# Keys of the first batch projected first, and the steps behind the attention set closer together

### What does this kernel compute?

```python
# x, ctx: (8, 256, 256); 16 heads of 16; 8 experts of width 1024, 2 taken per token
def attention(q, kv):                      # q = layernorm(x), kv = ctx
    qh, kh, vh = (heads(t @ W.T + b) for t, W, b in ((q, Wq, bq), (kv, Wk, bk), (kv, Wv, bv)))
    attn = softmax(einsum('bhqd,bhkd->bhqk', qh, kh) * 16 ** -0.5)
    return merge(attn @ vh) @ Wo.T + bo
x = x + attention(layernorm(x), ctx)
t = layernorm(x)
probs = softmax(t @ Wr.T); top_v, top_i = top_k(probs, 2); top_v /= sum(top_v)
for e in range(8):
    w_e = sum(where(top_i == e, top_v, 0))
    x = x + (gelu(t @ W1[e].T + b1[e]) @ W2[e].T + b2[e]) * w_e
```

### What was edited?

New step numbers pull the work behind the values closer together (the last step of a batch is 69, not 83) and put the transposed scores 14 steps behind the scores. The small results share banks of the values. The second normalisation writes into the buffer of the residual and not in place. Keys and values of the first batch are projected ahead of its queries. The chunks of the last two experts start in the last batch, ordered by when their room comes free. Constants are made in pieces, later, and inputs that are needed late are loaded later. The padding stores wait for the ends of the regions and no longer for the whole table.

```diff
-FIRST, LAST = -52, H * (B - 1) + 86
-LAG_ST = 15
+FIRST, LAST = -52, H * (B - 1) + 72
+LAG_ST = 14
 X_IN, LN1, ROOT1, NORM1, XT, XT_OUT = -52, (-48, -46), -45, (-42, -40), -37, -35
 Q, Q_OUT, Q_SPLIT, Q_STORE, Q_BACK = (-27, -26), -25, -24, -21, -15
 CTX_IN, K, K_OUT, K_SPLIT, K_STORE, K_BACK = -33, (-23, -22), -21, -19, -15, -11
 V_MM, V_OUT = (-19, -18), -17
 MAXT, MROW = (9, 17), (10, 18)
-PV, SUMMED, TURN, EVEN = (20, 24, 28, 32), (21, 25, 29, 33), (23, 27, 31, 35), (25, 29, 33, 37)
-OT, OT_OUT, X1, X1_ADD, X1_STORE = 39, 40, (49, 50), 51, 52
-RES_IN, RES_BIAS = 36, 48
-LN2, ROOT2, NORM2, SPLIT = (52, 54), 55, (57, 58), 59
-ROWT, ROWT_OUT, LOGIT, TOP, HOT, GAP_EXP = 63, 64, 69, (70, 71), 72, 73
-RANK, PLACE, WEIGHT, SCATTER = 74, (75, 76), (78, 79), (80, 81, 82, 83)
+PV, SUMMED, TURN, EVEN = (19, 23, 27, 31), (20, 24, 28, 32), (22, 26, 30, 34), (24, 28, 32, 36)
+OT, OT_OUT, X1, X1_ADD, X1_STORE = 37, 38, (40, 41), 42, 43
+RES_IN, RES_BIAS = 34, 38
+LN2, ROOT2, NORM2, SPLIT = (42, 43), 44, (45, 46), 47
+ROWT, ROWT_OUT, LOGIT, TOP, HOT, GAP_EXP = 50, 51, 53, (54, 55), 56, 56
+WEIGHT, RANK, PLACE, SCATTER = (58, 59), 61, (62, 63), (66, 67, 68, 69)
+K_FIRST, K_OUT_FIRST, K_SPLIT_FIRST, K_STORE_FIRST, K_BACK_FIRST = (-50, -49), -39, -38, -34, -28
+V_FIRST, V_OUT_FIRST = (-25, -24), -23
+Q_OUT_FIRST, Q_SPLIT_FIRST, Q_STORE_FIRST, Q_BACK_FIRST, CTX_SECOND = -28, -30, -27, -21, -22
+WARM = 5
 PR, VR, XB, ROUTE = 8, 4, 6, 11
-W_HIGH = [-18 + 4 * n for n in range(NCH * PRE)] + [H * (B - 1) + 36 + 4 * n for n in range(NCH * (E - PRE))]
-W_LOAD = [g - 6 for g in W_HIGH]
+CHUNKS = [(e, c) for e in range(PRE) for c in range(NCH)]
+CHUNKS += [(PRE, 3), (PRE + 1, 0), (PRE + 1, 1), (PRE, 0), (PRE, 1), (PRE + 1, 2), (PRE, 2), (PRE + 1, 3)]
+QSLOT = [(b + 1) % 3 for b in range(B)]
+W_HIGH = [-33, -31, -13, -12] + [6 + 4 * n for n in range(NCH * PRE - 4)]
+W_HIGH += [H * (B - 1) + at for at in (-10, 10, 14, 18, 22, 26, 34, 38)]
+W_LOAD = [-44, -43, -26, -25] + [g - 6 for g in W_HIGH[4:]]
...
-        xn2 = x1
+        xn2 = x_res
...
+        maxT_at = bank[4][0:16, 0:P]
+        rank_at = bank[5][:, 0:3 * E]
+        logit_at = bank[5][:, 0:JT * E]
...
+            if own is not None and g in (own, offset + H * whose):
+                return whose if g == own else None
...
-        bank_uses = {6: [("maxT0", MAXT[0], s_maxT_read, 2, 1), ("maxT1", MAXT[1], s_maxT_read, 2, 2), ("oT", OT, s_oT_read, 1, 1),
-                         ("rowT", ROWT, s_rowT_read, 1, 1), ("logit", LOGIT, s_logit_read, 1, 1), ("xT", XT, s_xT_read, 1, 1)],
-                     7: [("q", Q[0], s_q_read, 1, 1), ("x1", X1[0], s_x1_read, 1, 1), ("k", K[0], s_k_read, 1, 1),
-                         ("v", V_MM[0], s_v_out, 1, 1)]}
+        def staged(n, like):
+
+            return stage[:, n % 2, :] if len(like.shape) == 2 else stage[:, n % 2, :].rearrange("p (m w) -> p m w", w=C)
+
+
+
+        bank_uses = {4: [("values0", PV[0], s_o_read, 4, 1), ("values2", PV[2], s_o_read, 4, 3),
+                         ("maxT0", MAXT[0], s_maxT_read, 2, 1), ("maxT1", MAXT[1], s_maxT_read, 2, 2)],
+                     5: [("values1", PV[1], s_o_read, 4, 2), ("values3", PV[3], s_o_read, 4, 4),
+                         ("logit", LOGIT, s_logit_read, 1, 1), ("rank", RANK, s_rank_read, 1, 1)],
+                     6: [("oT", OT, s_oT_read, 1, 1), ("x1", X1[0], s_x1_read, 1, 1),
+                         ("rowT", ROWT, s_rowT_read, 1, 1), ("xT", XT, s_xT_read, 1, 1)],
+                     7: [("q", Q[0], s_q_read, 1, 1), ("k", K[0], s_k_read, 1, 1), ("v", V_MM[0], s_v_out, 1, 1)]}
+        first_use = {"k": K_FIRST[0], "v": V_FIRST[0]}
...
+            sp.dma_start(wq[:, :, :], wqT.rearrange("(k p) c -> p k c", p=P)).then_inc(s_wq_in, 16)
             sp.dma_start(wv[:, :, :], wvT.rearrange("(k p) c -> p k c", p=P)).then_inc(s_wv_in, 16)
-            sp.dma_start(wq[:, :, :], wqT.rearrange("(k p) c -> p k c", p=P)).then_inc(s_wq_in, 16)
-            sp.dma_start(wo[:, :, :], woT.rearrange("(k p) c -> p k c", p=P)).then_inc(s_wo_in, 16)
-            sp.dma_start(bo_bc[:, :], bo.partition_broadcast(P)).then_inc(s_bo_in, 16)
-            sp.dma_start(wr32[:, :, :], wrT.rearrange("(k p) e -> p k e", p=P)).then_inc(s_wr_in, 16)
-            sp.dma_start(b1_s[:, :], b1).then_inc(s_b1_in, 16)
-
-            sp.wait_ge(s_pad_made, 2)
-            sp.dma_start(routed[E * REG:E * REG + P, :], pad[:, :]).then_inc(s_pad_out, 16)
-            sp.dma_start(out[TOK:TOK + P, :], pad[:, 0:C]).then_inc(s_acc_pad_out, 16)
-
-            def load_weights(e, c):
-
-                n = NCH * e + c
+
+            def load_late_inputs():
+
+                sp.dma_start(wo[:, :, :], woT.rearrange("(k p) c -> p k c", p=P)).then_inc(s_wo_in, 16)
+                sp.dma_start(bo_bc[:, :], bo.partition_broadcast(P)).then_inc(s_bo_in, 16)
+                sp.dma_start(wr32[:, :, :], wrT.rearrange("(k p) e -> p k e", p=P)).then_inc(s_wr_in, 16)
+                sp.dma_start(b1_s[:, :], b1).then_inc(s_b1_in, 16)
...
                 if (b := batch_at(g, RES_IN)) is not None:
                     if b > 0:
-                        sp.wait_ge(s_x1_read, b)
+                        sp.wait_ge(s_row_parts, b)
...
-                    if n == NCH * PRE:
-                        sp.wait_ge(s_st_mm, H * B)
-                    if n == NCH * (PRE + 1):
-                        sp.wait_ge(s_pv_mm, 4 * B)
-                    load_weights(n // NCH, n % NCH)
+                    load_weights(n)
+                if g == XT:
+                    load_late_inputs()
+                if g == H:
+                    sp.wait_ge(s_pad_made, 2)
+                    sp.dma_start(routed[E * REG:E * REG + P, :], pad[:, :]).then_inc(s_pad_out, 16)
+                    sp.dma_start(out[TOK:TOK + P, :], pad[:, 0:C]).then_inc(s_acc_pad_out, 16)
...
-            sp.wait_ge(s_table, 3)
+            sp.wait_ge(s_pad_at, 1)
             sp.wait_ge(s_pad_out, 16)
             for e in range(0, E, 2):
                 row = sp.value_load(pad_at[0:1, e:e + 1], min_val=0, max_val=E * REG - P)
                 sp.dma_start(routed[ds(row, P), :], pad[:, :]).then_inc(s_pad_out, 16)
             sp.wait_ge(s_pad_out, 16 * (E + 1))
+            sp.wait_ge(s_table, 2)
...
-            pe.wait_ge(s_consts, 4)
+            pe.wait_ge(s_pad_zero, 1)
+            for n in range(WARM):
+                mm(bank[0][:, 0:2 * P], pad[:, 0:P], pad[:, 0:2 * P], start=True, stop=True)
+            pe.wait_ge(s_ident, 2)
...
-                if (b := batch_at(g, Q_OUT)) is not None:
+                if (b := batch_at(g, Q_OUT, Q_OUT_FIRST)) is not None:
                     act.wait_ge(s_q_mm, 2 * (b + 1))
-                    act.wait_ge(s_bqkv_in, 16)
-                    if b > 0:
-                        act.wait_ge(s_k_split, 2 * b)
+                    act.wait_ge(s_k_split, 2 * max(b, 1))
                     heads_T("q", 0).then_inc(s_q_read, 1)
-                if (b := batch_at(g, K_OUT)) is not None:
+                if (b := batch_at(g, K_OUT, K_OUT_FIRST)) is not None:
                     act.wait_ge(s_k_mm, 2 * (b + 1))
-                    act.wait_ge(s_q_split, 2 * (b + 1))
+                    if b > 0:
+                        act.wait_ge(s_q_split, 2 * (b + 1))
+                    else:
+                        act.wait_ge(s_bqkv_in, 16)
                     heads_T("k", KC).then_inc(s_k_read, 1)
...
-                        act.wait_ge(s_x1_out, 16 * (b + 1))
...
+                    e, c = CHUNKS[n]
+                    act.wait_ge(s_w_in[n % 2], 16 * (n // 2 + 1))
+                    if e >= PRE and c < 2:
+                        act.wait_ge(*((s_st_mm, H * (B - 1)) if e == PRE else (s_pv_mm, 4 * (B - 2))))
+                    if (e, c) == (PRE, 2):
+                        act.wait_ge(s_st_mm, H * B)
+                    if e == PRE + 1 and c >= 2:
+                        act.wait_ge(s_pv_mm, 4 * (B - 3 + c))
                     hi = halves(e, c)[0]
-                    A(hi, staged(c, hi), ACT.Copy, scale=WS).then_inc(s_w_high, 1)
-
-            act.wait_ge(s_table, 3)
+                    A(hi, staged(n, hi), ACT.Copy, scale=WS).then_inc(s_w_high, 1)
+
+            act.wait_ge(s_pad_at, 1)
...
-                        dve.wait_ge(s_row_parts, b)
+                        dve.wait_ge(s_x1_out, 16 * b)
+                        dve.wait_ge(s_xn2_done, 2 * b)
...
-            V.tensor_copy(pad_at[:, :], base[0:1, :]).then_inc(s_table, 1)
+            V.tensor_copy(pad_at[:, :], base[0:1, :]).then_inc(s_pad_at, 1)
...
+            G.memset(id32[:, :], 0.0).then_inc(s_ident, 1)
+            pool.wait_ge(s_ident, 1)
+            G.affine_select(out=id32[:, :], in_=id32[:, :], compare_op=ALU.not_equal, fill=1.0, base=0,
+                            pattern=[[-1, P]], channel_multiplier=1).then_inc(s_ident, 1)
...
+                if g == ROOT1 + 1:
+                    ones_of_k(0)
+                if g == K_SPLIT_FIRST + 1:
```

(163 more changed lines are left out.)

61 lines of the change are left out of this document (15 added, 46 removed).

### What did one profiled run look like?

The page is one execution under the profiler, slowest core; times in us unless marked ns, Lnnn a source line. Parts: engine busy times, 40 slices in busy tenths (PEclk is TensorE's granted clock), DMA queues, the critical chain, the costliest instruction groups (busy, mean ns, idle before and its releaser), DMA issues. The chain is left out here.

```text
span 515.1 us, 13928 instructions
## 1 busy us (share of the span) xinstructions
PE 421.2 (82%) x4592; PEld 318.6 (62%) x4592; DVE 354.6 (69%) x802; ACT 272.6 (53%) x665; POOL 178.9 (35%) x176
## 2 busy tenths in 40 slices
PE   0866978999989978984210899999999999999990
PEld 0543434555545534442210799999999999999990
DVE  4145688798998798446764277677777777677670
ACT  2353379779876676574420544544544544544540
POOL 6322412236255633544653022322322322322322
PEclk9977589899999999677655899999999999999996
DMA  5388576778825322128714222332332333333222
GB/s 157 100 237 265 141 192 187 188 196 237 208 76 151 115 75 86 44 82 272 218 70 142 56 32 47 55 54 46 55 53 48 56 49 49 55 52 47 45 32 22
DMA packets 52309, 55.29 MB, mean 107 GB/s; under 512 B 5904, under 2 KB 46992, under 8 KB 52112
## 3 DMA queue, kind: packets, MB, share of 16 engines
q1 hardware_dynamic: 44512, 44.26, 30.7%
q0 software_dynamic: 7152, 9.57, 11.4%
q10 hardware_dynamic: 576, 0.56, 0.3%
HBM read 37.06 MB, written 17.24 MB: 105 GB/s over the span
## 5 line engine op out<-in xcount | busy, mean ns | idle before, releaser
L1082 POOL DMA_INDIRECT out_x<-area x39 | 60.7, 1556 | 172.4 <-DVE area L976 166.4
L800 DVE TENSOR_REDUCE maxima<-banks 128x2 f32<-128x512 f32 x128 | 86.9, 686 | 22.4 <-PE banks L422 20.9
L657 ACT ACTIVATE area<-banks 128x512 f32<-128x512 f32 x128 | 75.4, 595 | 40.5 <-PE banks L434 38.4
L742 ACT ACTIVATE area<-banks,bias 128x128 f32<-128x128 f32 x312 | 84.9, 381 | 5.7 <-PE banks L597 1.4
L733 ACT ACTIVATE area<-bank 128x512 f16<-128x512 f16 x39 | 23.4, 599 | 118.3 <-PE bank L579 118.3
L616 PE MATMUL bank<-expert_weights,area 128*128 x312 | 85.1, 273 | 0.8 <-DVE area L959 0.8
L617 PE MATMUL bank<-expert_weights,area 128*128 x312 | 85.1, 273 | 0.0
L618 PE MATMUL bank<-expert_weights,area 128*128 x312 | 85.1, 273 | 0.0
L957 DVE TENSOR_SCALAR area<-area 128x512 f16<-128x512 f32 x78 | 34.9, 447 | 55.9 <-ACT area L742 55.8
L422 PE MATMUL banks<-area,expert_weights 48*128 48x256 f16 x256 | 51.2, 291 | 12.0 <-DVE maxima L800 12.0
L847 DVE SCALAR_TENSOR_TENSOR expert_weights<-weights_in,expert_weights 128x1024 f16<-128x1024 f32 x32 | 40.7, 1273 | 24.3 <-ACT expert_weights L720 24.3
(11 more groups left out here) (142 smaller groups left out, 926.9 us busy)
## 6 DMA issues: line engine op xcount, KB each, us to landing
weights_in<-in_w SPq DMA_DIRECT2D x32, 512.0 KB, 4.5
area<-routed_rows SPq DMA_DIRECT2D x39, 136.0 KB
expert_weights<-q_parts SPq DMA_DIRECT2D x48, 64.0 KB
area<-k_parts SPq DMA_DIRECT2D x48, 64.0 KB, 3.4
x_in<-in_x SPq DMA_DIRECT2D x8, 256.0 KB, 3.2
area<-in_ctxT SPq DMA_DIRECT2D x8, 256.0 KB, 3.0
q_parts<-area SPq DMA_DIRECT2D x8, 256.0 KB, 2.5
k_parts<-area SPq DMA_DIRECT2D x8, 256.0 KB
```

The lines of the kernel that those rows point to most:

```text
L657: A(Pe[:, h % PR, :, :], T_b[h % 2], ACT.Exp, scale=float(D) ** -0.5).then_inc(s_exp_done, 1)
L742: A(h32[:, m, :], up_b[t % 2][:, m, :], ACT.Gelu, bias=b1_s[:, ds(e * MC + m, 1)], scale=1 / (XS * WS)).then_inc(s_gelu_done, 1)
L800: V.tensor_reduce(mx[:, :].rearrange("p (i s j h) -> p i s j h", i=2, s=2, j=JT)[:, h // 8, h % 2, :, h % 8 // 2], S_b[h % 2], X, ALU.max) ...
L1082: G.indirect_dma_start(out=out[:, :], out_offset=bass.IndirectOffsetOnAxis(ap=xr[:, t % XB, R_ID:R_ID + 1].bitcast(u32), axis=0), in_=y[:, ...
```

### How long did it take before?

| what | us |
|---|---|
| time, median of three runs (lowest to highest) | 518.62 (513.72 to 520.78) |
| profiled execution: time, span | 516.89, 515.1 |
| tensor engine (PE), vector (DVE), scalar (ACT), GpSimd (POOL) busy | 421.2, 354.6, 272.6, 178.9 |
| PE busy, 45 to 230 us | 168.43 |
| PE busy, 230 to 245, 245 to 260, 260 to 275, 275 to 290 us | 7.44, 3.38, 1.74, 5.37 |
| PE busy, 302 to 515 us | 201.28 |
| eight weight chunks split on DVE from 235 us on: busy, idle before them | 9.8, 5.2 |

### What was predicted before the run?

The tensor engine was taken to bound the kernel in the attention heads and expert tiles; 518.6 - 9 (start) - 11 (drain) - 4 (padding) + 3 (costs) = 497.6 us, predicted as 497 us, between 484 and 511.

### What happened to the run time?

Change in run time: +5.8%.

The kernel after takes 548.16 us in the median of four runs (543.41 to 553.66) where the one before takes 516.17 us: the ratio is 1.058, with a 95% interval of 1.0454 to 1.0706. It was forecast faster and is 5.8% slower, which is some 30 us.

The account below looks back on a forecast made before the run.

Parts of the forecast that it names:

- the change barely touches the work of either: Tensor engine's two long stretches, attention heads and expert tiles: work said to stay nearly the same, the change acting on fill and drain.
- 3 us for tighter lags, shared banks and weight chunks: Cost set against the gains: six weight chunks moved into the last batch, tighter lags and shared banks, 3 us.
- The prediction's rival: Heads: lag one shorter plus shared banks stalls tensor engine 0.2 us on 128 heads, 25 us, ending near 523; no separate chance.
- The drain: Between last head and first expert tile: last division to scatter positions falls from 32 us to perhaps 21, gain 11 us.
- starting the padding earlier: Before the first expert tile: padding stores start before the table of tiles, an overlap worth about 4 us more.
- The start: Fill before the first scores: keys first takes key product, reads and buffer turns off the chain, 9 us estimated.

### Why was the prediction wrong?

**The main cause.** The kernel became slower, 548.16 us against 516.17, because a lag of 14 heads between scores and transposed scores, where it had been 15, puts the two products of a step on the same half of the tensor engine's rows (even heads lie on partitions 0 to 63, odd ones on 64 to 127). On opposite halves the four matmuls of a step ran in 0.32 us at the full clock, on the same half in 0.54. With the transposed scores of each pair of heads taken in swapped order, so that the halves are opposite at lag 14, the kernel after fell to 526.15 us, which by the ratios to the kernel before (1.058 and 1.0187) gives back 20 of the 30 us lost; the same swap in the kernel before, which makes its halves equal and changes nothing else but that order, raised that from 514.33 to 560.17 us. The Trainium skill, page "TensorEngine Tiling (Array Packing)", section Key Properties, says that different tiles of the array can load weights and multiply in parallel; taking each half of the rows for such a tile, the trace agrees for the multiplying, with pairs that start 0.00 to 0.01 us apart on opposite halves.

The longer products are only part of that loss. By an estimate, 0.22 us on each of 128 heads is 28 us at the full clock, of the 56 us by which the tensor engine was busy longer over the heads when the halves of the kernel before were made equal (207.78 us in place of 151.80); the rest went with the granted clock, which fell there from 0.91 to 0.75. In the kernel after, a batch at the full clock took 25.6 us with the halves equal and 24.2 with the pairs swapped, while over all heads the swap raised the granted clock from 0.76 to 0.87.

**The step that failed: "the change barely touches the work of either".** The prediction took the tensor engine as the bound of the attention, rightly, and then counted only the matmuls, which are the same. It did not ask which of them overlap. A table of busy time doesn't show that; the timeline does, where the scores and the transposed scores began within a hundredth of a microsecond of each other. Against the gain it set 3 us for tighter lags, shared banks and weight chunks; in the trace the heads took 223.3 us in place of 167.6.

**The prediction's rival named the right constant and half of the mechanism.** It said that the lag, one head shorter, with shared banks, would stall the tensor engine some 0.2 us per head and give 25 us back. The lag did cost about that, 20 us, but by longer matmuls and a lower clock and not by a stall, so that the size agrees by luck: with lag 15 put back the kernel took 525.1 us, and with lag 14 and swapped pairs 526.15, so the shorter lag is free when the halves are opposite. Of a stall for the returning rows of maxima the trace with lag 14 and swapped pairs shows 1.9 us in all. The shared banks did come with a stall, which is the second cause.

**Second cause: steps set too close.** With the halves repaired, the tensor engine still waited 26.8 us, between 40 and 260 us, for the division of the values (13.6 before the maxima are transposed and 8.9 before the ranks, both of which go into banks that hold the values, and 4.3 before the values are transposed). Dividing one step earlier removed these waits and 13.8 us of time, down to 512.36 us; that the shared banks as such are at fault was not tried. The prediction had named shared banks only as part of its rival and priced them within the 3 us.

**The drain was sized rightly.** The prediction gave 21 us from the last division to the positions and 4 us for starting the padding earlier. The trace shows 19.6 us, where it had been 31.9, and 3.6 us won behind it. But the total did not fall by these 16 us: in the kernel with both repairs, the pairs swapped and the division one step earlier, the drain from the last maximum to the first tile is 17.6 us shorter than before and the heads are 17.7 us longer. Of the 17.7 us the tensor engine is busy for 6.6 (158.35 in place of 151.80) and idle for 11.1, and its waits for maxima grew by about as much, from 12.0 to 22.9. The vector engine, which makes the maxima, is busy among the heads for 148.95 us in place of 142.10, with 385 instructions in place of 349: work that used to run in the drain. Whether that alone delays the maxima was not tried.

**The start gained 2 us, where 9 had been counted, and not by the keys.** The first batch's keys were indeed done early, but the first scores began at 40.60 us, before at 40.41. The prediction followed one batch; the queues hold the second and third batch in between. What was won is the wait behind these scores, 0.78 us in place of 3.12, since no weight chunk is split there any more. In the kernel with both repairs the first maximum comes 4.7 us earlier than before, and that is what it is faster by (512.36 us against 517.23 of the kernel before, run beside it), as drain and heads cancel. When the third batch's normalisation was moved behind the second batch's projections as well, scores began at 31.76 us and the time stayed the same (512.73 against 512.36), because the moved steps then held up the next scores. So the first score was not the bound of the fill.

### What carries over to other kernels?

Before a lag between two products in a loop is changed, look in the timeline whether they start together, and on which partitions: its parity can decide whether they overlap. Between the step that reads a bank and the one that writes it again leave more than one step when the reader is an engine that runs behind, and count a shorter drain as a gain only after asking where its work goes: here 17.6 us won in it stood against 17.7 us more in the loop. A fill is as long as what stands in the queues before the first item, later batches among them.

### What was not expected of the hardware?

Two matmuls with 48 and 49 rows run side by side when their operands lie on opposite halves of the partitions, and one behind the other on the same half, with no mark in the program for either; in the kernel before this is worth 46 us (514.33 against 560.17). The granted clock went along: over the heads it was 0.91 of the full one (the mean of stretches at 2.4 and at 1.2 GHz) with the products side by side, and 0.75 when that kernel's halves were made equal, where the tensor engine was busy for 207.78 of 216.60 us. In that run, from 84.56 to 123.30 us, it was granted 1.2 GHz throughout while it was busy without a gap; a batch took 38.7 us there, against 24.2 at 2.4 GHz later in the same run. Why the clock was lower was not tried, so how the loss divides between the clock and the longer products is known only by the estimate above.
